# Idle transposes ahead of the first rows, and routing scores ahead of the next graph's transposes, in a graph network with a routed feed-forward

**Profile.** How to read it: one execution, slowest core, us unless ns; L and a number is a source line. 1 busy time by engine, 2 the same in 40 slices (tenths; PEclk the granted TensorE clock), 3 DMA queues, 4 the chain that set the end, 5 groups by cost and what they waited for, 6 DMA issues and landing times.

```text
span 671.6 us, 11999 instructions
## 1 busy us (share of the span) xinstructions
PE 636.1 (95%) x3703; PEld 543.8 (81%) x3703; DVE 493.1 (73%) x1287; ACT 344.7 (51%) x744; POOL 338.4 (50%) x337
## 2 busy tenths in 40 slices
PE   6999999999999999999999999999999988797995
PEld 4788788778778878878878778999987778797995
DVE  4768887997898798798798757665756676845554
ACT  4336338337435723823743558686653356572341
POOL 3213322256636636646654760550075766777773
PEclk8999999999999999999999989999999999997999
DMA  9415613112511512412250127585451235644332
GB/s 327 154 56 155 222 63 124 65 54 71 185 44 48 191 56 68 177 51 79 90 154 16 53 67 248 150 245 169 112 146 55 55 91 152 185 130 114 84 98 75
DMA packets 71658, 78.61 MB, mean 117 GB/s; under 512 B 10142, under 2 KB 57644, under 8 KB 71596
## 3 DMA queue, kind: packets, MB, share of 16 engines
q1 hardware_dynamic: 63360, 62.62, 29.7%
q0 software_dynamic: 7168, 14.69, 7.5%
q10 hardware_dynamic: 1068, 0.53, 0.3%
HBM read 56.71 MB, written 21.10 MB: 116 GB/s over the span
## 4 chain that ended last, share of the span: by engine, by line
PE 60%; POOL 13%; DVE 13%; issue 7%; ACT 4%; DMA 2%; DVEq 0%; SPq 0%; POOLq 0%
PE banks L1327 24%; PE banks L1320 19%; POOL got L635 11%; PE banks L1449 5%; PE banks L1481 5%; PE banks L1282 4%; PE banks L1303 2%; PE banks L1436 1%; DVE stats L861 1%; ACT rt L749 1%; POOL sorted_x L616 1%; DVE rt L1107 1%; ACT rt L759 1%; DVE hT L1111 1%; DMA x<-in_x_dram 1%
## 5 line engine op out<-in xcount | busy, mean ns | idle before, releaser
L616 POOL DMA_INDIRECT sorted_x<-xr,rows_now x112 | 113.5, 1013 | 89.2 <-DVEq L969 57.4
L1320 PE MATMUL banks<-A,hN_hi 128*128 128x512 f32 x384 | 153.4, 400 | 0.2
L1320 PE MATMUL banks<-A,hN_lo 128*128 128x512 f32 x384 | 150.2, 391 | 0.0
L603 POOL TENSOR_TENSOR zh<-zt,hT 128x512 f32<-128x512 f32 x42 | 55.0, 1310 | 163.5 <-ACT zt L751 163.5
L635 POOL DMA_INDIRECT got<-sorted_y,slots x112 | 111.4, 995 | 41.9 <-issue 37.8
L1320 PEld LDWEIGHTS banks<-A,hN_hi 128*128 128x128 f32 x384 | 72.4, 188 | 17.2 <-DVE hN_lo L1030 2.8
L737 ACT ACTIVATE ag_hi<-banks 128x512 fp32r<-128x512 f32 x48 | 28.6, 596 | 111.8 <-PE banks L1320 111.8
L1320 PEld LDWEIGHTS banks<-A,hN_lo 128*128 128x128 f32 x384 | 72.3, 188 | 14.3
L1449 PE MATMUL banks<-xT,w 128*128 128x128 f32 x512 | 63.4, 277 | 6.3 <-DVE w L1161 5.7
L1449 PEld LDWEIGHTS banks<-xT,w 128*128 128x128 f32 x512 | 59.9, 192 | 8.3 <-DVE w L1161 7.3
L1327 PE MATMUL banks<-ag_hi,wi_hi 128*128 128x512 f32 x144 | 59.8, 416 | 2.3 <-DVE ag_lo L1075 2.3
(11 more groups left out here) (182 smaller groups left out, 1272.1 us busy)
## 6 DMA issues: line engine op xcount, KB each, us to landing
stage<-in_adj_dram SPq DMA_DIRECT2D x64, 512.0 KB, 4.4
xg<-sorted_x SPq DMA_DIRECT2D x128, 64.0 KB
sorted_y<-yo SPq DMA_DIRECT2D x32, 256.0 KB
out_dram<-x SPq DMA_DIRECT2D x7, 512.0 KB, 3.9
sorted_x<-xr,rows_now POOLq DMA_INDIRECT x112
got<-sorted_y,slots POOLq DMA_INDIRECT x112
sorted_x<-zeros SPq DMA_DIRECT2D x18, 64.0 KB
w_raw<-in_L_ffn_W_dram SPq DMA_DIRECT2D x1, 1024.0 KB, 5.8
```

Source lines behind the costliest of these rows:

```text
L603: nc.gpsimd.tensor_tensor(zh[c][:, :], zt[c][:, :], hidden(l, hT)[:, c, :], ALU.mult).then_inc(zh_done, 1)
L616: nc.gpsimd.indirect_dma_start(out=sorted_x[round_of(b)], out_offset=bass.IndirectOffsetOnAxis(ap=rows_now[:, t, k:k + 1].bitcast(U32), ax ...
L1320: ins = nc.tensor.matmul(AG[c], h[:, t, :], A[b % 2 if b < LAST else 0][:, t, CH * c:CH * c + CH], start=(t == 0 and h is hidden(l, hN_hi) ...
```

**Starting point.**

| what | value |
|---|---|
| time, median of 3 (lowest to highest) | 671.32 us (669.26 to 674.8) |
| the profiled execution's own time | 673.41 us |
| its span in the trace | 671.6 us |
| TensorE (PE) busy | 636.1 us, 95% |
| VectorE (DVE) busy | 493.1 us, 73% |
| ScalarE (ACT) busy | 344.7 us, 51% |
| GpSimd (POOL) busy | 338.4 us, 50% |
| share of TensorE in the chain that ended last | 60% |
| mean granted clock of TensorE | 0.982 |

**Computes.**

```python
A = (adj != 0).astype(x.dtype)
h = x
for i in range(3):
    m = jnp.einsum('bnd,de->bne', h, weight[i])
    aggr = jnp.einsum('bst,bsd->btd', A, m)
    h = _gru_cell(aggr, h, w_ih, w_hh, b_ih, b_hh)
...
gate_scores = x @ Wg + bg
_, idx = jax.lax.top_k(gate_scores, K)          # K = 2 of E = 8
mask = jax.nn.one_hot(idx, E, dtype=x.dtype).sum(axis=-2)
h = jax.nn.gelu(jnp.einsum('td,edh->teh', xf, W1) + b1[None], approximate=False)
y = jnp.einsum('teh,ehd->ted', h, W2) + b2[None]
out = jnp.einsum('ted,te->td', y, mf)
...
x = x + _L0_gnn_ref(_layernorm(x, axis=-1), ...)
x = x + _L0_ffn_ref(_layernorm(x, axis=-1), ...)
```

**Patch.** Two things are done. After the transpose of the biases, and ahead of the first rows' transposes, TensorE makes 24 transposes of the identity into the bank TR[1], which nobody reads. And in layer 2 of graphs 1 to 6 the scores move ahead of the transposes of the next graph's input, into the bank IN instead of TR[0]; VectorE adds their bias (biased) ahead of that layer's conversion, TensorE waits for that addition before it writes IN for chunk 0, and in graphs 1 to 5 the two comparisons (compare) run between VectorE's work on the next input's chunk 0 and the cell's wait for the tanh of chunk 0, no longer at the layer's end.

```diff
--- before.py
+++ after.py
@@ -86,9 +86,8 @@
         both("mid1", b)
         if b >= 1:
             both("result", b - 1)
+            order.append(("scores", b - 1, 0))
         both("in", b + 1)
-        if b >= 1:
-            order.append(("scores", b - 1, 0))
     order.append(("count", LAST - 2, 0))
     routing(LAST - 1)
     order.append(("count", LAST - 1, 0))
@@ -441,6 +440,7 @@
         block = whole.enter_context(nc.Block())
 
         WARM = 16
+        WARM_AGAIN = 24
 
         FIRST_X = 5
 
@@ -902,13 +902,15 @@
                 need(dve, r_xr, b)
                 moments(b, r_st, r_mean_var, r_veps, r_shift, r_stats, r_mv, r_scale_in)
 
-            def compare(b, tr):
+            def biased(b, tr):
                 dve.wait_ge(tr_full, turn("scores", b) + 1)
                 if b == 0:
                     dve.wait_ge(gate_loaded, 32)
                 nc.vector.tensor_tensor(sc[:, :, :], tr[:, 0:T * E].rearrange("p (t e) -> p t e", t=T),
                                         bgb[:, :].rearrange("p (o e) -> p o e", o=1).to_broadcast([P, T, E]),
                                         ALU.add).then_inc(tr_free, 1)
+
+            def compare(b):
                 dve.wait_ge(tr_free, turn("scores", b) + 1)
                 mine = sc[:, :, :].rearrange("p t (i o) -> p t i o", o=1).to_broadcast([P, T, E, E])
                 other = sc[:, :, :].rearrange("p t (o j) -> p t o j", o=1).to_broadcast([P, T, E, E])
@@ -932,8 +934,7 @@
                 nc.vector.tensor_scalar(sel_bf[:, 0:T, :], rank[:, :, :], TOP - 0.5, None, ALU.is_lt).then_inc(gate, 1)
                 nc.vector.tensor_scalar(sel[:, :, :], rank[:, :, :], TOP - 0.5, None, ALU.is_lt).then_inc(gate, 1)
 
-            def gates(b, tr):
-                compare(b, tr)
+            def gates(b):
                 break_ties(b)
                 select(b)
 
@@ -1076,6 +1077,8 @@
                     if l == 0 and 1 <= b < LAST:
                         for c in range(2):
                             residual(b - 1, c, TR[c])
+                    if l == 2 and 1 <= b < LAST:
+                        biased(b - 1, IN)
                     if l == 2:
                         converts(b, 6)
                     for c in range(2):
@@ -1098,6 +1101,8 @@
                             node_major_lo(b, l, 0)
                         if l == 2 and more:
                             input_turned_lo(b + 1, c)
+                        if l == 2 and c == 0 and 1 <= b < LAST - 1:
+                            compare(b - 1)
                         if l == 2 and c == 1 and b in HEAD:
                             step(HEAD[b], STRETCH[HEAD[b]][0] - 2)
                         if l == 0 and c == 0:
@@ -1130,7 +1135,7 @@
                     if l == 1 and b == LAST - 1:
                         table_rows(0)
                     if l == 2 and 1 <= b < LAST - 1:
-                        gates(b - 1, TR[0])
+                        gates(b - 1)
                     if b == LAST:
                         totals("G", l)
 
@@ -1161,7 +1166,7 @@
                         ins = nc.vector.tensor_copy(w1[k][:, h, :], w1_raw[:, bass.ds(expert[m][h], 1), :].rearrange("p o c -> p (o c)"))
                     ins.then_inc(w1_set, 1)
                 if s == 0 and i == AT[0]["gates"]:
-                    compare(LAST - 2, TR[0])
+                    compare(LAST - 2)
                     break_ties(LAST - 2)
                 if s == 0 and i == AT[0]["gates"] + 1:
                     select(LAST - 2)
@@ -1173,7 +1178,8 @@
                 if i == AT[s]["norm"]:
                     norm(late)
                 if i == AT[s]["scores"] + 1:
-                    compare(late, TRF)
+                    biased(late, TRF)
+                    compare(late)
                     break_ties(late)
                 if i == AT[s]["scores"] + 2:
                     select(late)
@@ -1357,6 +1363,8 @@
                 need(pe, t2_done, n)
                 if n == 0:
                     pe.wait_ge(wi_low, 3)
+                if l == 2 and c == 0 and 1 <= b < LAST:
+                    pe.wait_ge(tr_free, turn("scores", b - 1) + 1)
                 if b == LAST and l == 0 and c == 0:
                     pe.wait_ge(yo_made, STRETCH[0][1])
                 products(IN, wi_hi[:, l, 2, :], wi_lo[:, l, 2, :], r_hi, r_lo, True, True).then_inc(in_full, 1)
@@ -1400,14 +1408,16 @@
                     if l == 0 and routed:
                         for c in range(2):
                             output_turn("last", b - 1, 2, c, TR[c])
+                    if l == 2 and routed:
+                        pe.wait_ge(tr_free, turn("result", b - 1, 1) + 1)
+                        pe.wait_ge(t2_done, n)
+                        scores(b - 1, IN)
                     if l == 2 and b < LAST:
                         input_turn(b + 1, 0)
                     from_ag(b, l, 0)
                     if l == 2 and b < LAST:
                         input_turn(b + 1, 1)
                     from_h(b, l, 1)
-                    if l == 2 and routed:
-                        scores(b - 1, TR[0])
                     if l == 2 and b in HEAD:
                         step(HEAD[b], STRETCH[HEAD[b]][0] - 2)
                     from_ag(b, l, 1)
@@ -1536,6 +1546,9 @@
                 nc.tensor.matmul(FUSED[l][:, 0:384], wT[:, l, :], wihT, start=True, stop=True).then_inc(w_fused, 1)
             pe.wait_ge(biases_loaded, 32)
             nc.tensor.transpose(BIASES, brow, ident[0:6, 0:6]).then_inc(biases_turned, 1)
+
+            for i in range(WARM_AGAIN):
+                nc.tensor.transpose(TR[1][:, 0:P], ident[:, :], ident[:, :])
             input_turn(0, 0)
             pe.wait_ge(ln_second, 1)
             input_turn(0, 1)
```

**Effect.** The edit cost 2.0% of the run time.

The changed kernel took 686.98 us (median of 5, 683.56 to 688.02) beside 671.95 us for the kernel before; the ratio is 1.0205, 95% interval 1.0172 to 1.0238. The profiled execution took 683.56 us with a span of 681.8 us; it is the shortest of the five.

What follows compares the result with a forecast made beforehand. The prediction took TensorE, busy in 95% of the span, to set the pace. From 671.3 us, -1.6 for the start and +1.0 for the moved scores gave 670.7, lowered to 670.3 in case the conversion gets out of the way; range 666.8 to 673.2.

Steps and rivals of the forecast that it cites:

- A wait of about half a microsecond per graph from scores first: Layer 2, graphs 1 to 5: TensorE would wait for the second chunk's rt as graph 0 does, 0.53 us, +2.6 us.
- the comparisons ahead of the held conversion: Layer 2, graphs 1 to 5: compare ahead of VectorE's stretched conversion, with the expected rt wait still totalling +2.6 us.
- The slower outcome that the prediction named: Graphs 1 to 5: compare and stretched conversion add up, 1.3 us more stall each, +6.5, near 674 us; slower given 0.03.
- the main sum: Whole kernel: 671.3 - 1.6 for the start + 1.0 for the moved scores = 670.7 us.
- The waits for the choice of experts: TensorE's five waits for sel_bf, 0.56 us each: earlier scores remove 2.8 us, but a later second chunk keeps 1.2.
- The start: Before graph 0's aggregation: idle transposes fill TensorE's gap, aggregation starts near 18.0 instead of 19.35; about -1.6 us in all.
- the clock would stay up: Start of kernel: filling TensorE's 3.18 us gap should avoid the 0.50 clock, so nine gate products need about 2 us, not 4.
- VectorE's second wi_lo: Start of kernel: aggregation also waits for it; it ended at 18.22 us and moves forward only some 0.3 us.

**Why the prediction was wrong.**

**The main cause.** The change made the kernel 15 us slower, mainly because in five graphs TensorE waited 2.7 us, 13.4 us in all, for VectorE's rt of the second chunk in layer 2, which reads the bank HN and so frees it for TensorE's next products. Two things made rt late. Scores ahead of chunk 0's products took 1.85 us from the time between the two chunks, and the two comparisons, put into VectorE's work there, pushed v and h (the last two steps of the first chunk's cell) behind the start of GpSimd's subtraction of the next input. v and h were then held beside GpSimd's work: v took 2.89 us and h 1.64, where each had taken 0.69. With the subtraction cut to an eighth and all else as changed, v took 0.95 us and h 0.69, TensorE no longer waited for rt, and the kernel took 667.96 us, 0.9912 times the kernel before. With only the comparisons put back at the layer's end it took 678.31 us, 1.0071 times the kernel before, so scores first has a part of its own in the loss and the comparisons have the rest.

**A wait of about half a microsecond per graph from scores first: right, but only half of the mechanism.** The prediction expected that graphs 1 to 5 too would wait for the second chunk's rt, because the scores no longer keep the two chunks apart. The size was read from graph 0 of the kernel before, which has no scores between the chunks and waits 0.53 us. With the comparisons put back at the layer's end the five graphs waited just so, 0.54 us each and 3.2 us in all with graph 0.

**The step that failed: the comparisons ahead of the held conversion were priced at nothing in that wait.** VectorE's conversion of the next adjacency already ran beside the subtraction, stretched to 2.90 us, until rt was due. The 0.53 us was kept "with compare now ahead of that conversion", as if 1.2 us of comparisons would vanish in the time for which the conversion is held anyway. But on VectorE the comparisons came ahead of v and h in the program, and what they pushed into GpSimd's time was v and h. The subtraction held v, and by the time v was done GpSimd had begun its next product, zh of the second chunk, which held h. So two operations of GpSimd in a row held two of VectorE, and the conversion came after both: 2.7 us of waiting instead of 0.53. The slower outcome that the prediction named (comparisons and held conversion add up, +1.3 us per graph, 674 us) pointed here and was sized too small: it counted only the comparisons' own length, and its sum left out the 2.6 us of waiting that the main sum has, with which it would have come to 676 us or more.

**It is not v that is delicate.** With the comparisons moved behind h, v and h took 0.69 us and the comparisons 2.90 and 1.75; TensorE's wait stayed at 2.8 us and the kernel took 688.43 us. The Trainium skill, in SBUF — State Buffer, section "Who interferes with whom", says that a VectorE instruction with two SBUF inputs contends with a GpSimd instruction that reads SBUF, and that issue order decides which of the two is blocked. The traces agree: v, h and both comparisons have two inputs in SBUF; v, which in the changed kernel began 0.21 us after the subtraction, ended 0.55 us after it, and h, which in the kernel before began 0.26 us ahead of the subtraction, kept its 0.69 us.

**The waits for the choice of experts: 1.2 of the 2.8 us were expected to stay, none did.** TensorE itself came 2.7 us later to them. That this gain was hidden in a larger loss shows in the run without the long subtraction: there the waits for rt are gone, and of the 2.8 us 0.5 are left.

**The start: 1.6 us expected, aggregation began 0.5 us earlier.** Here the expectation failed that with the gap filled the clock would stay up. The 24 transposes did fit into the gap, taking 2.84 us. But the clock, still 1.00 up to 14.8 us, averaged 0.57 between 15.3 and 17.5 us, so the nine gate products still ran mostly at 1.2 GHz: they took 3.63 us up to aggregation where about 2 were expected and 3.97 had been measured. VectorE's second wi_lo was not what aggregation waited for, as it ended at 18.07 us, close to the estimate, and aggregation began at 18.84. In the run with the comparisons at the layer's end the clock stayed at 1.00 through the first 25 us, but there the rows' transposes began only at 13.82 us and the second wi_lo ended at 18.78, and aggregation began at 18.87; so no trace shows the gain of the clock with the rest of the start unchanged. Alone, the idle transposes gave 672.26 us against 673.10, with aggregation only 0.16 us earlier; there too the clock fell (0.62 from 15.3 to 17.5 us). Why it fell with the gap filled is not shown.

**Why 15 us and not 10.** The profiled execution is 10.2 us longer in span than the one before, and the waits within the five graphs account for about that (+13.4 for rt, -2.8 for the choice of experts). The other four runs of the changed kernel took 3.2 to 4.5 us more, with a mean granted clock of 0.973 to 0.977 where the profiled one had 0.987. Where it was lower in these four is not known, but the trace with the comparisons behind h shows what a wait of this length can add: in four of its five graphs the clock fell to 0.50 (1.2 GHz) within 0.8 us of TensorE's resuming after 2.81 us, in the changed kernel's profile in one of five. By the times from one resuming to the next, three of the four falls cost about 0.65, 2.1 and 0.8 us (estimates from these two traces). That such falls make up the rest is likely and not shown.

**What to carry to other kernels.**

When work is moved on VectorE, list what it pushes: here each operation with two inputs in SBUF that slid behind the start of a GpSimd operation on SBUF was held beyond that operation's end, and the next one by GpSimd's next. Two inputs are not needed for it: the conversion, which has one, took 2.86 us beside the subtraction and 0.68 elsewhere. A held operation that costs nothing today (here the conversion) marks a spot where inserted work can cost more than its length: 1.2 us of comparisons turned 0.5 us of waiting into 2.7. And moving a piece of work ahead of one of two chunks takes its length from the slack between them, though TensorE's total stays the same.

**What the runs showed of the hardware.**

VectorE's work that takes one of its inputs from PSUM ran unhindered beside GpSimd's zh. In the kernel before, the addition of IN (L1089) lay wholly beside zh and kept its 0.69 us:

```profile
123.28 1.30 POOL L603 TENSOR_TENSOR zh<-zt,hT 128x512 f32<-128x512 f32 x1 [1.26 <-ACT zt L751]
123.32 0.69 DVE L1089 TENSOR_TENSOR rt<-banks,rt 128x512 f32<-128x512 f32 x1
```

TensorE's clock was at 0.50 after some of the new waits and not after others. This is TensorE by stretch around two waits, of 2.81 us each, of the kernel with the comparisons moved behind h (us, busy (instructions), granted clock, DMA share, GB/s):

```profile
124.00:126.90 2.90, 0.13 (x1) 0.92 0.00 0
126.90:128.00 1.10, 1.06 (x3) 0.50 0.64 149
```

```profile
243.00:249.00 6.00, 5.81 (x14) 0.50 0.41 131
```

After the first of these waits the clock was back at 1.00 from 130 us on, after the other it stayed at 0.50 for the whole 6 us. Matmuls of 512 columns started 0.43 us apart there instead of 0.23.
